# A mixture-of-experts stage with its weights kept in SBUF and copied by VectorE to the place where TensorE reads them

### What does this kernel compute?

```python
xn = layernorm(x)                         # x: 4 x 1024 x 128, f32
attn = softmax(rope(q) @ rope(k).T / sqrt(8)) @ v      # 16 heads of 8 columns
gate = softmax(xn @ gate_w + gate_b)      # 8 experts
vals, idx = top_k(gate, 2)
h = gelu(xn @ w1[e] + b1[e])              # 128 -> 256, for each expert e
h = gelu(h @ w2[e] + b2[e])               # 256 -> 256
y = h @ w3[e] + b3[e]                     # 256 -> 128
out = x + attn + sum over the two chosen e of vals * y[e]
```

### What does the change do?

All eight experts' weights are loaded once, in the last attention step ahead of the stage, into an SBUF region (`parts`) that is idle by then. In the loop VectorE reads the expert's number, and copies the four bias columns with the 768 columns of layers 1 and 2 (`stage_front`), and the 128 columns of the last bias with the 256 columns of layer 3 (`stage_back`), to one of two fixed places. ScalarE, TensorE and SyncE no longer see the expert's number. SyncE loads only rows in the loop.

```diff
+        w_st = part(0, 2 * WCOLS).rearrange("p (a n) -> p a n", a=2)
+        w_all = parts[:].bitcast(F32)...rearrange("p (e n) -> p e n", e=E_)
...
+            def load_expert(e):
+                sp.dma_start(w_all[:, e, 0:HID], w1[e]).then_inc(S["w_loaded"], 16)
+                sp.dma_start(w_all[:, e, HID:3 * HID]..., w2[e]...).then_inc(S["w_loaded"], 16)
+                sp.dma_start(w_all[:, e, 3 * HID:WCOLS]..., w3[e]...).then_inc(S["w_loaded"], 16)
...
+                    if t == SPLIT - 1 and j in EXPERT_LOADS:      # (2, 3, 4, 5, 6, 7, 9, 10)
+                        sp.wait_ge(S["scores_done"], t * UNITS + 2 * j)
+                        load_expert(EXPERT_LOADS.index(j))
...
             with sp.Fori(0, (SLOT_TILES - 3) // 2) as i:
                 load_rows(i * 2 + 3, 1)
-                e = expert_of(i * 2 + 3)
-                load_w1(i * 2 + 3, 1, e)
-                load_w3(i * 2 + 2, 0)
-                load_w2(i * 2 + 3, 1, e)
                 load_rows(i * 2 + 4, 0)
...
             def gelus(j, par):
-                e = act.value_load(expert_i[0:1, bass.ds(j, 1)], min_val=0, max_val=E_ - 1)
...
-                        ins = nc.scalar.activation(dst[:, par, k, :], src[k][:, 0:ST], ACT.Gelu, bias=bias[:, bass.ds(e, 1), k])
+                        ins = nc.scalar.activation(dst[:, par, k, :], src[k][:, 0:ST], ACT.Gelu, bias=b12_st[:, par, n, k:k + 1])
...
+            def stage_front(j, par, e, first=False):
+                if not first:
+                    dve.wait_ge(S["g2_done"], j - 1)
+                nc.vector.tensor_copy(b12_st[:, par], b12[:, :, bass.ds(e, 1), :]...)
+                nc.vector.tensor_copy(w_st[:, par, 0:3 * HID], w_all[:, bass.ds(e, 1), 0:3 * HID]...).then_inc(S["wa_made"], 1)
+            def stage_back(j, par, e, first=False):
+                if not first:
+                    dve.wait_ge(S["l3_done"], j - 1)
+                    dve.wait_ge(S["y_made"], j + 1)
+                nc.vector.tensor_copy(b3_st[:, par], b3_sb[:, bass.ds(e, 1), :]...)
+                nc.vector.tensor_copy(w_st[:, par, 3 * HID:WCOLS], w_all[:, bass.ds(e, 1), 3 * HID:WCOLS]...).then_inc(S["wb_made"], 1)
...
+            dve.wait_ge(S["w_loaded"], 16 * 3 * E_)
+            for n in range(2):
+                e = expert_of(n)
+                stage_front(n, n, e, True)
+                stage_back(n, n, e, True)
...
+            def expert_turn(j, par, first=False):
+                e = expert_of(j + 2)
+                copy_xsT(j + 2, par)
+                stage_front(j + 2, par, e)
+                finish_y(j, par, first)
+                stage_back(j + 2, par, e)
...
             def layer1(j, par):
-                pe.wait_ge(w1_in[par], in_count(j, par))
+                pe.wait_ge(S["wa_made"], j + 1)
...
             def layer3(j, par):
-                pe.wait_ge(w3_in[par], in_count(j, par))
+                pe.wait_ge(S["wb_made"], j + 1)
```

More of the change, by code:

```diff
@@ L46 @@
 ROWS = 4 * D
+WCOLS = 4 * HID
 VG = C + E_
@@ L82 @@
          (2, 15): 11, (3, 2): 12, (3, 3): 13, (3, 4): 14, (3, 5): 15, (3, 6): 16, (3, 7): 17, (3, 10): 18}
+EXPERT_LOADS = (2, 3, 4, 5, 6, 7, 9, 10)
 def aux_of_turn(t, half):
@@ L136, in build @@
         b12 = sb("b12", [P, 2, E_, 2])
-        b1_sb, b2_sb = b12[:, 0], b12[:, 1]
         zeros = sb("zeros", [P, HALF // 2])
@@ L175, in build @@
         t_cos, t_sin, rot = (part(lo, N).rearrange("p (u n) -> p u n", u=2) for lo in (6144, 7168, 8192))
-        w1_sb = part(0, 512).rearrange("p (a n) -> p a n", a=2)
-        w2_sb = part(512, 1024).rearrange("p (a k n) -> p a k n", a=2, k=2)
-        w3_sb = part(1536, 512).rearrange("p (a k n) -> p a k n", a=2, k=2)
+        w_st = part(0, 2 * WCOLS).rearrange("p (a n) -> p a n", a=2)
+        w1_sb = w_st[:, :, 0:HID]
+        w2_sb = w_st[:, :, HID:3 * HID].rearrange("p a (k n) -> p a k n", k=2)
+        w3_sb = w_st[:, :, 3 * HID:WCOLS].rearrange("p a (k n) -> p a k n", k=2)
+        w_all = parts[:].bitcast(F32).rearrange("p g s n -> p (g s n)").rearrange("p (e n) -> p e n", e=E_)
         xs_sb = part(2048, 512).rearrange("p (a k c) -> p a k c", a=2, k=2)
@@ L186, in build @@
         gath = part(6656, 2 * GATHER * C).rearrange("p (k c) -> p k c", c=C)
+        b3_st = part(7936, 2 * C).rearrange("p (a c) -> p a c", a=2)
+        b12_st = part(8192, 8).rearrange("p (a l h) -> p a l h", a=2, l=2)
         ps = ctx.enter_context(nc.psum_tensor("ps", [P, 4096], F32))
@@ L213, in build @@
             o_copied norm_chain bound_made flag_made
-            w1_in0 w1_in1 w2_in0 w2_in1 w3_in0 w3_in1 xs_in0 xs_in1 xs_turned xsT_made
+            w_loaded wa_made wb_made xs_in0 xs_in1 xs_turned xsT_made
             l1_done l2_done l3_done g1_done g2_done y_made y_stored0 y_stored1
@@ L218, in build @@
         S = {n: sem(n) for n in names}
-        parts_stored, rot_made, hi_made, again_made, lo_made, sq_made, y_stored, w1_in, w2_in, w3_in, xs_in, rope_loaded = (
+        parts_stored, rot_made, hi_made, again_made, lo_made, sq_made, y_stored, xs_in, rope_loaded = (
             [S[f"{n}{k}"] for k in range(4 if n == "parts_stored" else 2)] for n in ("parts_stored", "rot_made", "hi_made", "again_made", "lo_made", "sq_made", "y_stored",
-                                                       "w1_in", "w2_in", "w3_in", "xs_in", "rope_loaded"))
+                                                       "xs_in", "rope_loaded"))
         block = ctx.enter_context(nc.Block())
@@ L280, in _ @@
                              parts[:, :, 3, :].bitcast(F32)).then_inc(S["x_zeroed"], 16)
-            def expert_of(j):
-                return sp.value_load(expert_i[0:1, bass.ds(j, 1)], min_val=0, max_val=E_ - 1)
+            def load_expert(e):
+                sp.dma_start(w_all[:, e, 0:HID], w1[e]).then_inc(S["w_loaded"], 16)
+                sp.dma_start(w_all[:, e, HID:3 * HID].rearrange("p (k n) -> p k n", k=2),
+                             w2[e].rearrange("(k p) n -> p k n", p=P)).then_inc(S["w_loaded"], 16)
+                sp.dma_start(w_all[:, e, 3 * HID:WCOLS].rearrange("p (k n) -> p k n", k=2),
+                             w3[e].rearrange("(k p) n -> p k n", p=P)).then_inc(S["w_loaded"], 16)
             def load_rows(j, par, first=False):
@@ L288, in load_rows @@
                 sp.dma_start(xs_sb[:, par], slots_x_d[bass.ds(j * ST, ST), :].rearrange("(k p) c -> p k c", p=P)).then_inc(xs_in[par], 16)
[L290 to L304, removed]
             swaps = {p: job[1] for p, job in JOBS.items() if job[0] == "swap" and job[2]}
@@ L332, in _ @@
                                      b3.rearrange("(a e) c -> a (e c)", a=1).partition_broadcast(P)).then_inc(S["bias_loaded"], 16)
[L333 to L338, removed]
+                        for k in range(4):
+                            sp.wait_ge(parts_stored[k], 16 * B)
+                    if t == SPLIT - 1 and j in EXPERT_LOADS:
+                        sp.wait_ge(S["scores_done"], t * UNITS + 2 * j)
+                        load_expert(EXPERT_LOADS.index(j))
                     if (t, j) == (SPLIT - 1, MT + 1):
@@ L348, in _ @@
             load_rows(2, 0)
-            load_w1(2, 0, expert_of(2))
-            load_w2(2, 0, expert_of(2))
             with sp.Fori(0, (SLOT_TILES - 3) // 2) as i:
                 load_rows(i * 2 + 3, 1)
-                e = expert_of(i * 2 + 3)
-                load_w1(i * 2 + 3, 1, e)
-                load_w3(i * 2 + 2, 0)
-                load_w2(i * 2 + 3, 1, e)
                 load_rows(i * 2 + 4, 0)
[L358 to L361, removed]
             load_rows(SLOT_TILES, 1)
-            load_w3(SLOT_TILES - 1, 0)
             for t in range(SPLIT, STEPS - 1):
@@ L566, in gelus @@
             def gelus(j, par):
-                e = act.value_load(expert_i[0:1, bass.ds(j, 1)], min_val=0, max_val=E_ - 1)
-                for ready, signal, src, dst, bias in (("l1_done", "g1_done", h1_ps, h1, b1_sb), ("l2_done", "g2_done", h2_ps, h2, b2_sb)):
+                for n, (ready, signal, src, dst) in enumerate((("l1_done", "g1_done", h1_ps, h1), ("l2_done", "g2_done", h2_ps, h2))):
                     for k in range(2):
                         act.wait_ge(S[ready], j * 2 + (k + 1))
-                        ins = nc.scalar.activation(dst[:, par, k, :], src[k][:, 0:ST], ACT.Gelu, bias=bias[:, bass.ds(e, 1), k])
+                        ins = nc.scalar.activation(dst[:, par, k, :], src[k][:, 0:ST], ACT.Gelu, bias=b12_st[:, par, n, k:k + 1])
                     ins.then_inc(S[signal], 1)
-            act.wait_ge(S["routed"], 2)
-            act.wait_ge(S["wT_copied"], 3)
             gelus(0, 0)
@@ L873, in copy_xsT, with expert_of @@
                 nc.vector.tensor_copy(xsT[:, par, :], xs_ps[par][:, 0:ST]).then_inc(S["xsT_made"], 1)
+            def expert_of(j):
+                return dve.value_load(expert_i[0:1, bass.ds(j, 1)], min_val=0, max_val=E_ - 1)
+            def stage_front(j, par, e, first=False):
+                if not first:
```

(29 more changed lines are left out.)

### Where does the old version spend its time?

The page is one execution under the profiler, slowest core; times in us unless marked ns, Lnnn a source line. Parts: engine busy times, 40 slices in busy tenths (PEclk is TensorE's granted clock), DMA queues, the critical chain, the costliest instruction groups (busy, mean ns, idle before and its releaser), DMA issues.

```text
span 698.3 us, 13752 instructions
## 1 busy us (share of the span) xinstructions
PE 624.9 (89%) x4314; PEld 276.8 (40%) x4314; DVE 199.8 (29%) x544; ACT 564.0 (81%) x697; POOL 222.0 (32%) x235
## 2 busy tenths in 40 slices
PE   8689999999999998888999999998888888888885
PEld 5233433222223222227888888884222222222221
DVE  5563356642332232012112121121112120220214
ACT  3689998899999999994444444447999999999995
POOL 3501025228666767401111111113333333324200
PEclk9899999999999999999999999999999999999999
DMA  7791022413442443424666666662112121112204
GB/s 207 215 384 65 31 90 93 152 46 136 145 146 87 151 136 122 147 68 141 188 186 189 190 194 187 186 192 63 57 54 59 62 68 49 53 48 66 69 8 123
DMA packets 74020, 84.75 MB, mean 121 GB/s; under 512 B 7168, under 2 KB 51104, under 8 KB 73984
## 3 DMA queue, kind: packets, MB, share of 16 engines
q1 hardware_dynamic: 67296, 70.03, 32.1%
q0 software_dynamic: 5968, 13.51, 6.3%
q10 hardware_dynamic: 720, 0.71, 0.4%
HBM read 49.76 MB, written 33.42 MB: 119 GB/s over the span
## 4 chain that ended last, share of the span: by engine, by line
PE 49%; ACT 21%; issue 16%; DVE 6%; ACTq 5%; DMA 1%; POOL 1%; DVEq 0%; SPq 0%; POOLq 0%
PE ps L1119 19%; ACT probs L555 18%; PE ps L1152 11%; PE ps L1104 8%; PE ps L1072 4%; ACTq L567 3%; PE ps L1128 3%; ACT work L571 2%; PE ps L1144 1%; PE ps L1162 1%; PE ps L1037 1%; DVE o_sb L756 1%; DVE xn_all L649 1%; DVE stats L612 1%; DMA q_st<-parts 1%
## 5 line engine op out<-in xcount | busy, mean ns | idle before, releaser
L555 ACT ACTIVATE probs<-ps 128x1024 f32<-128x1024 f32 x512 | 481.6, 1040 | 20.4 <-PE ps L1104 13.6
L1119 PE MATMUL ps<-probs,v_st 128*32 128x512 f32 x2048 | 274.7, 608 | 44.5 <-ACT probs L555 33.4
L571 ACT ACTIVATE work<-ps,b 128x256 f32<-128x256 f32 x156 | 69.6, 472 | 92.1 <-PE ps L1152 69.1
L1104 PEld LDWEIGHTS ps<-q_st,k_st 32*128 32x128 f32 x1024 | 49.5, 182 | 225.0 <-ACT probs L555 191.8
L1104 PE MATMUL ps<-q_st,k_st 32*128 32x512 f32 x1024 | 130.8, 500 | 8.4 <-DMA q_st<-parts 3.8
L492 POOL DMA_INDIRECT work<-slots_y_d,slot_i x64 | 60.4, 944 | 122.3 <-PE ps L1119 110.5
L1119 PEld LDWEIGHTS ps<-probs,v_st 128*32 128x32 f32 x2048 | 41.1, 108 | 118.3 <-ACT probs L555 90.8
L1152 PE MATMUL ps<-work 128*128 128x256 f32 x312 | 76.6, 388 | 10.1 <-ACT work L571 9.6
L475 POOL DMA_DIRECT2D slots_y_d<-work x39 | 27.9, 714 | 156.7 <-DVE work L880 151.6
L452 POOL DMA_INDIRECT slots_x_d<-xn_all,slot_i x64 | 62.1, 971 | 46.8 <-PE ps L1119 32.1
L756 DVE COPY o_sb<-ps 128x512 f32<-128x512 f32 x32 | 22.1, 691 | 150.9 <-PE ps L1119 150.8
(11 more groups left out here) (141 smaller groups left out, 328.8 us busy)
## 6 DMA issues: line engine op xcount, KB each, us to landing
work<-in_L_ffn_w_dram SPq DMA_DIRECT2D x78, 128.0 KB, 2.3
work<-in_L_ffn_w_dram SPq DMA_DIRECT2D x39, 256.0 KB, 3.1
k_d<-parts SPq DMA_DIRECT2D x8, 1024.0 KB, 5.6
q_d<-parts SPq DMA_DIRECT2D x8, 1024.0 KB, 5.0
q_st<-q_d SPq DMA_DIRECT2D x30, 256.0 KB, 2.8
k_st<-k_d SPq DMA_DIRECT2D x30, 256.0 KB, 2.8
slots_x_d<-parts SPq DMA_DIRECT2D x5, 1024.0 KB, 11.7
work<-slots_x_d SPq DMA_DIRECT2D x40, 128.0 KB, 2.7
```

Source lines behind the costliest of these rows:

```text
L555: nc.scalar.activation(probs[:, j % PROB_RING, 2 * pair:2 * pair + 2, :], score_slot(j, pair).rearrange("p (h n) -> p h n", h=2), ACT.Exp, ...
L571: ins = nc.scalar.activation(dst[:, par, k, :], src[k][:, 0:ST], ACT.Gelu, bias=bias[:, bass.ds(e, 1), k])
L1104: ins = nc.tensor.matmul(score_slot(j, h // 2)[:, (h % 2) * HALF:(h % 2 + 1) * HALF], k_st[32 * h:32 * h + ROWS, mt * P:(mt + 1) * P], q_s ...
L1119: ins = nc.tensor.matmul(o_ps[32 * h:32 * h + 32, :], v_st[:, mt, h, :], probs[:, j % PROB_RING, h, :], start=(mt == 0), stop=(mt == MT - 1))
```

### What were the times without the change?

| | |
|---|---|
| time, median of 3 runs | 698.5 us (698.48 to 702.03) |
| the profiled execution: its time, its span | 700.03 us, 698.3 us |
| busy: PE, ACT, DVE, POOL | 89%, 81%, 29%, 32% |
| from 440 to 460 us: PE, PEld, DVE, ACT busy | 18.83, 16.33, 4.15, 8.92 us |
| the same stretch: granted clock, DMA share, GB/s | 1.00, 0.64, 186 |
| weights loaded in the expert stage | 78 loads of 128 KB and 39 of 256 KB |

### What did the forecast say?

The prediction took TensorE, with short waits for ScalarE's gelus, to bound the expert stage. From 698.5 us it took about 8.4 us for the loop less 0.9, 7.5 us, giving 691 us, range 686.5 to 700.

### Did it help?

New time over old: 0.9734, so faster.

The changed kernel takes 681.21 us (median of 8 runs, 680.73 to 682.87), beside 700.38 us for the kernel before (8 runs, 698.48 to 702.03). The ratio is 0.9734, with a 95% interval of 0.9718 to 0.9750: 2.7% faster. The forecast was 691 us, at best 686.5.

What follows compares the result with a forecast made beforehand.

Steps and rivals of the forecast that it cites:

- 8.4 us for the loop: Expert stage: the predicted gain over 38 tiles, each going from 4.16 to 3.94 us.
- TensorE runs at its own 3.94 us: Expert stage: of a 4.28 us tile TensorE works 3.94 and idles 0.34; without that wait, 3.94 remains.
- end about half a microsecond sooner: ScalarE's two gelus, 0.84 us, end that much sooner without the register read, more than TensorE's 0.34 us wait.
- No weight load ends a wait in this chain; the weights' DMA is hidden.: Expert stage's chain of waits: loading weights holds up nothing there.
- VectorE needs 3.0 us a tile: Expert loop: VectorE's copies and passes, 2.3 us, become 3.0 with a register read of 0.72, within TensorE's 3.94.
- The way to the other side: Expert loop: over 1 us more on VectorE makes it the bound at about 4.4 us, 708 us; slower's chance 0.14.
- should cost at most a microsecond: Weight loads ahead of the expert stage, in an attention step bound by ScalarE's exponentials: at most 1 us at the start.
- the low end, 686.5: Whole kernel: the fastest time in the predicted range of 686.5 to 700 us.

### Why was the prediction right about the cause and short by half?

The main cause is that ScalarE no longer reads the expert's number between the layer-2 gelus of one tile and the layer-1 gelus of the next. TensorE could not start the next layer 2 before those gelus, and this circle, not TensorE's work, set the 4.16 us of a tile. With the read alone moved to a time when ScalarE stood idle, and all weights still loaded from HBM, the kernel took 686.24 us, 14.0 less than before. With the read, and the bias addressed by it, put back into the changed kernel it took 696.99, 15.8 more than after. The forecast named this cause, and that much was right: it had the read leave ScalarE, and layer 2 wait for no gelu. It gave 8.4 us for the loop, and the loop gained 17.2.

**The step that failed is the term "TensorE runs at its own 3.94 us".** It took the 1.97 us of layer 2 in the trace before as TensorE's own work and only the 0.34 us ahead of it as loss. After the change layer 2 takes 1.73 us and a tile 3.70. The sum 38 x (4.16 - 3.94) = 8.4 us should have been 38 x (4.163 - 3.711) = 17.2 us. The trace before had the number, in the chain of waits one row behind layer 2:

```profile
447.25 1.97 PE ps L1152 x8
449.21 0.86 PE ps L1144 x4
```

Both are matmuls of the same shape, 128x256 in f32, with a weight load each. Layer 1 (L1144) takes 0.86 / 4 = 0.215 us a matmul, so eight take 1.72 us, and 0.25 us of layer 2's "busy" was not work. What it is shows in the timelines. Layer 1, layer 3 (the L1162 of before) and layer 2's first weight loads before the change:

```profile
453.10 1.03 PE L1144 MATMUL ps<-work 128*128 128x256 f32 x4
...
454.18 1.06 PE L1162 MATMUL ps<-work 128*128 128x128 f32 x8
...
455.55 1.59 PEld L1152 LDWEIGHTS ps<-work 128*128 128x128 f32 x8 [0.50 <-issue]
```

The first load stood behind the wait for the gelu, 0.03 us ahead of layer 2's first matmul at 455.58, and layer 3 had ended at 455.24; the eight matmuls are recorded as 1.97 us. After the change the first load starts at 403.48 us, 0.11 ahead of its matmul at 403.59, while layer 3 runs until 403.76; the eight are recorded as 1.89 us. So 0.08 of the 0.25 us is the weight load that no longer comes ahead, and 0.17 us is the start under layer 3's last matmul (by the recorded ends of matmuls, which are modelled). With 0.65 us of short activations on ScalarE put in the read's place, the kernel took 685.87 us and layer 2 1.86 us, though TensorE was recorded as busy for all of the time: the load started with its matmul, and the eight were recorded as 1.99 us. So a late gelu first costs the lead of the weight load, which no idle time of its matmuls shows, and only then the start under layer 3 and idle time. The Trainium skill, "TensorE: Matmul & The Clock Gate", "Step-by-step: what each phase is for", says that TensorE pulls a weight load ahead of matmuls that still run. This trace agrees: 403.48 us for the load, with layer 3 running from 402.70 to 403.76 us.

**That the two gelus "end about half a microsecond sooner".** About right, and a little low. From the start of layer 1 to the end of the last layer-1 gelu it was 2.22 us on average before (1.94 to 2.44 in tiles 3 to 39; 455.44 - 453.10 = 2.34 in the tile above) and 403.16 - 401.62 = 1.54 after, 0.68 us sooner; a tile gained 0.45 of that, and the rest is slack now. With six short activations in the read's place that gelu ended 0.41 us later than after the change, and a tile was only 0.126 us longer.

**"No weight load ends a wait in this chain; the weights' DMA is hidden."** True of the kernel before, and no weight load ends a wait at the new pace either, but the loads are not free there: the rows come late behind them. With only ScalarE's read moved, a tile took 3.814 us and not 3.71: SyncE, which had 14.1 us of waiting for TensorE over the stage, had 0.2 left, and issued the rows late. With its reads taken out as well, a fixed expert's weights loaded in their place, it was 3.725. So once the loop is quick, the other part of the change, weights and reads off SyncE, is worth 38 x 0.103 = 3.9 us. With ScalarE's read in place it was worth 38 x (4.163 - 4.085) = 3.0 us in another way, by a shorter step from the gelu to layer 2 (0.05 us and not 0.14), whose cause is open. The forecast had no term for either.

**That VectorE needs 3.0 us a tile, "within 3.94".** Right, and too careful. The copies of 768, 256 and 128 columns were put at 0.92, 0.31 and 0.15 us from a tensor-with-tensor pass; they took 0.555, 0.286 and 0.227. The bias copy took 0.163. VectorE's turn is 2.0 us, and it still waits 1.7 us a tile. The way to the other side, a turn of VectorE of 4.4 us, was far off. The Trainium skill, "VectorE: DVE Perf Modes", "Mode 2×_2P — use both read ports for one tensor", says that a copy within SBUF runs at twice the rate in f32, and an addition of two tensors does not. The trace agrees: (555 - 286) / 512 = 0.53 ns a column for the copies within SBUF, about 1.04 for copies from PSUM (691 ns for 512 columns, 424 for 256), and 1221 ns for an addition of 1024 columns, 1.19 a column with its fixed part.

**That the loads ahead of the stage "should cost at most a microsecond".** No cost of theirs shows, but the start that came out the same is partly chance: layer 2 of the first tile starts at 318.29 us and at 318.21 before. Two things of 1.4 to 1.5 us cancel there. The profiled run after reached the last steps of attention 1.5 us later, and had that delay by its first scores (at 25.41 us, at 23.99 before), far ahead of any work that changed; the granted clock from 10 to 20 us was 0.83, and 1.00 before. And ScalarE's table load of 1.28 us, which before came after the wait for layer 1 (at 315.93 us), now comes ahead of it (at 315.57, with layer 1 at 316.60), a gain that the forecast did not have.

**The range.** TensorE at its 3.94 us gives 698.5 - 8.4 = 690.1 us; the low end, 686.5, is 12 us off, a tile of 4.16 - 0.32 = 3.84 us, and the forecast does not say from what. The 3.70 us that TensorE needs lie below both: a figure taken from a stretch that itself followed a wait cannot be a floor. The median of the kernel before was also 1.9 us higher over eight runs (700.38) than over the three that the sum started from (698.5).

### What carries over to other kernels?

A matmul that follows a wait is not a measure of TensorE's own work: compare it, per instruction, with one of the same shape that waited for nothing, and take the floor of a loop from that. Where a loop runs through two engines, every step of the other engine between two of TensorE's waits counts, and a register read in its queue can be moved into time when that engine stands idle at the price of a few lines. Before pricing the gain, look which queue has little waiting left, since it can be the next bound: SyncE's had 14.1 us over the 38 tiles, 0.37 us in each, and a tile became 0.35 us shorter before it bound the loop.

### What was not expected of the hardware?

- TensorE was recorded as busy for 100.00 of 100 us in the changed kernel and in the one with six short activations on ScalarE, though their tiles took 3.71 and 3.84 us, at a granted clock of 1.00; the second's layer 2 took 1.86 us for the same eight matmuls that took 1.73.
- Without the read of one number, and the address work around it, ScalarE's last layer-1 gelu ended 0.68 us sooner against layer 1 on average, not far from the 0.84 us that the two gelus themselves took; six activations of one column took only 0.65 us in the same place.
- A VectorE copy of only 4 columns in SBUF took 0.163 us, and one of 768 columns 0.555.
